# Second attention: how the negated row maxima reach the query stack, and how the value products are grouped

## The edit

The row maxima are reduced negated. One small minimum on VectorE joins the two halves of the keys, and a rounded part and its remainder are written by VectorE (phases 0 to 3, 5 and 7) or by GpSimd (the others). Four transfers per phase, issued by ScalarE, then write the parts as rows 48 and 49 of each head in the query stack. A first product takes every fourth query, so that the four numbers of one partition lie next to each other in the destination. Turns, joins, the zeroed tile and the blanking of the query rows are gone. The value products of two periods run together in every second period, and the lead of the first products is 13 periods.

```diff
 PERIODS = 8 * PH
-AHEAD = 12
+AHEAD = 13
...
+def parted_by(m):
+
+    return "pool" if m in (4, 6) or m > 7 else "dve"
...
-                q0 = qh * TILE + 128 * qt
                 for e in (1, 0):
                     rows = slice(64 * e, 64 * e + PARTS)
-                    last = mm(ps[:, bank + e, :], stack(b)[rows, 0, pr, q0:q0 + 128], stack(b)[rows, 1, pr, tile(kh)])
-                last.then_inc(sem("s1_2"), 1)
-
-            def l2_turn(m, bank):
-                pe.wait_ge(sem("zmax"), m + 1)
-                for qt in range(4):
-                    o = TILE * (m % 2) + C * qt
-                    last = nc.tensor.transpose(ps[:, bank, C * qt:C * (qt + 1)], zmax[:, o:o + C], ident)
+                    queries = stack(b)[rows, 0, pr, tile(qh)].rearrange("p (q t) -> p t q", t=4)[:, qt]
+                    last = mm(ps[:, bank + e, :], queries, stack(b)[rows, 1, pr, tile(kh)])
...
-                    pe.wait_ge(sem("p1"), freed[at["max", m, 0]])
+                    pe.wait_ge(sem("rows_in"), 64 * (m + 1))
...
-                pe.wait_ge(sem("exp2"), 2 * j + 2)
+                if j % 2 == 0:
+                    pe.wait_ge(sem("exp2"), 2 * j + 4)
...
-                if p >= 2:
+                if p >= 3 and p % 2:
+                    l2_values(p - 3)
                     l2_values(p - 2)
-                if q < PERIODS + 2:
-                    for e in range(first + 1 if q < PERIODS else ends[q - 1], ends[q]):
+                if q < PERIODS:
+                    for e in range(first + 1, ends[q]):
...
+            def max_rows(m):
+                b, pr, qh = phase(m)
+                act.wait_ge(sem("low"), m + 1)
+                if m:
+                    act.wait_ge(sem("rows_in"), 64 * m)
+                for e in range(2):
+                    for a in range(2):
+                        row = 64 * e + PARTS + a
+                        act.dma_start(stack(b)[row:row + 1, 0, pr, tile(qh)].bitcast(F32).rearrange("o (q t) -> o q t", t=4),
+                                      parts[:, m % 2, e, a, :].bitcast(F32)).then_inc(sem("rows_in"), 16)
...
+                if q % 8 == 2 and 8 < q < PERIODS + 8:
+                    max_rows(q // 8 - 1)
...
-            def maxima(m, bank):
-                w = ps[:, bank, 0:8]
-                half = slice(TILE * (m % 2), TILE * (m % 2 + 1))
-                z, zr = (a[:, half].rearrange("p (g x) -> p g x", x=64) for a in (zmax, zmaxr))
-                dve.wait_ge(sem("p1"), freed[at["first", 8 * m + 7, 0]])
-                dve.wait_ge(sem("p8"), m + 1)
-                v.tensor_reduce(w, mx[:, 16 * (m % 2):16 * (m % 2) + 16].rearrange("p (k g) -> p g k", k=2), AXIS.X, ALU.max).then_inc(sem("m16"), 1)
-                dve.wait_ge(sem("m16"), m + 1)
+            def maxima(m):
+                n, q = neg_max[:, 8 * (m % 2):8 * (m % 2) + 8], mx[:, 16 * (m % 2):16 * (m % 2) + 16]
+                dve.wait_ge(sem("p1"), 8 * m + 8)
                 if m > 1:
-                    dve.wait_ge(sem("s1_2"), taken[at["max", m - 2, 0]])
-                elif m == 0:
-                    dve.wait_ge(sem("zero_max"), 1)
-                v.tensor_scalar(zr[:, :, PARTS], w, -1.0, None, ALU.mult).then_inc(sem("zhi"), 1)
-                dve.wait_ge(sem("zhi"), m + 1)
-                v.scalar_tensor_tensor(zr[:, :, PARTS + 1], w, -1.0, z[:, :, PARTS], ALU.mult, ALU.subtract).then_inc(sem("zmax"), 1)
+                    dve.wait_ge(sem("low"), m - 1)
+                v.tensor_tensor(n, q[:, 0:8], q[:, 8:16], ALU.min).then_inc(sem("widest"), 1)
+
+            def max_parts(m):
+                n = neg_max[:, 8 * (m % 2):8 * (m % 2) + 8].rearrange("p (q e) -> p q e", e=2)
+                hi, lo = (parts[:, m % 2, :, a, :].rearrange("p e q -> p q e") for a in range(2))
+                dve.wait_ge(sem("widest"), m + 1)
+                if m > 1:
+                    dve.wait_ge(sem("rows_in"), 64 * (m - 1))
+                if m:
+                    dve.wait_ge(sem("low"), m)
+                v.tensor_copy(hi, n).then_inc(sem("high"), 1)
+                dve.wait_ge(sem("high"), m + 1)
+                v.tensor_tensor(lo, n, hi.bitcast(F32), ALU.subtract).then_inc(sem("low"), 1)
...
-                    v.tensor_reduce(mx[:, o:o + 2], ps[:, bank:bank + 2, :], AXIS.X, ALU.max).then_inc(sem("p1" if i % 8 < 7 else "p8"), 1)
+                    v.tensor_reduce(mx[:, o:o + 2], ps[:, bank:bank + 2, :], AXIS.X, ALU.max, negate=True).then_inc(sem("p1"), 1)
                     if i % 8 == 7:
-                        maxima(i // 8, bank)
-                elif kind == "max":
-                    b, pr, qh = phase(i)
-                    dve.wait_ge(sem("s1_2"), taken[e])
-                    v.tensor_tensor(stack(b)[:, 0, pr, tile(qh)], ps[:, bank, :], stack(b)[:, 0, pr, tile(qh)].bitcast(F32), ALU.add).then_inc(sem("p1"), 1)
...
-                for a in range(2):
-                    for rows in (slice(32, 64), slice(96, 128)):
-                        pool.wait_ge(sem("blank"), blanks[0]) if blanks[0] else pool.wait_ge(sem("zero_max"), 1)
-                        g.memset(stack(b)[rows, a, :, :].bitcast(F32), float(a)).then_inc(sem("blank"), 1)
-                        blanks[0] += 1
+                for rows in (slice(32, 64), slice(96, 128)):
+                    if blanks[0]:
+                        pool.wait_ge(sem("blank"), blanks[0])
+                    g.memset(stack(b)[rows, 1, :, :].bitcast(F32), 1.0).then_inc(sem("blank"), 1)
+                    blanks[0] += 1
```

More of the change, by code:

```diff
@@ L200, in l2_order @@
     order, ends = [], []
[L201 to L205, removed]
+    for r in range(PERIODS):
+        order.append(("first", r, 0))
         order += L2_JOBS.get(r, ())
         ends.append(len(order))
-    slot, done, freed, at, c, p, f = [], [], [], {}, -1, 0, 0
+    slot, done, at, c, p = [], [], {}, -1, 0
     for kind, i, k in order:
@@ L211, in l2_order @@
         c += not (loose or k)
-        p += kind in ("first", "max")
-        f += kind == "max" or kind == "first" and i % 8 < 7
+        p += kind == "first"
         slot.append(-1 if loose else slot[at[kind, i, 0]] if k else c)
         done.append(p)
-        freed.append(f)
         at[kind, i, k] = len(slot) - 1
-    return order, slot, done, freed, at, ends
+    return order, slot, done, at, ends
+def parted_by(m):
+    return "pool" if m in (4, 6) or m > 7 else "dve"
 W3 = [("wq3", C), ("wk3", C), ("wv3", C), ("wo3", C), ("lkg", C), ("lkb", C), ("aw1", 2048), ("aw2", 512),
@@ L274, in build @@
         mx = sb("mx", [C, 64])
-        mm16 = sb("mm16", [C, 16])
+        neg_max = sb("neg_max", [C, 16])
+        sb("parts", [C, 32])
+        parts = rounded("partsr", "parts", 0, [C, 32])[:, :].rearrange("p (s e a q) -> p s e a q", s=2, e=2, a=2)
         r_tab = sb("r_tab", [C, TABN])
-        zmaxr = rounded("zmaxr", "r_tab", W3N + 2048, [C, 1024])
-        zmax = zmaxr[:, :].bitcast(F32)
         r_stk = sb("r_stk", [C, 12288])
@@ L481, in build @@
         DEN, BC, HB, CEN, VAR = {20: 0, 22: 1, 24: 2, 26: 3}, {21: 0, 23: 1, 31: 2, 33: 3}, {25: 0, 28: 1}, {27: 0, 30: 1}, {29: 0, 32: 1}
-        order, slot, taken, freed, at, ends = l2_order()
+        order, slot, taken, at, ends = l2_order()
         conv_end = len(PE_TAPS) - 1
@@ L518, in _ @@
                 sp.wait_ge(sem("nlo"), b)
-                sp.wait_ge(sem("blank"), 4 if b == 1 else 12)
+                sp.wait_ge(sem("blank"), 2 if b == 1 else 6)
                 for head in range(HG):
@@ L794, in slot_free @@
                 kind, i, k = order[e]
[L795 to L798, removed]
+                if kind == "first":
+                    pe.wait_ge(sem("p1"), taken[e])
                 elif kind == "nproj":
@@ L830, in l2_entry @@
                     l2_first(i, bank)
-                elif kind == "max":
-                    l2_turn(i, bank)
                 elif kind == "proj":
@@ L1487, in l2_entry @@
                     o = 16 * (i // 8 % 2) + 8 * (i % 2) + i // 2 % 4 * 2
-                    v.tensor_reduce(mx[:, o:o + 2], ps[:, bank:bank + 2, :], AXIS.X, ALU.max).then_inc(sem("p1" if i % 8 < 7 else "p8"), 1)
+                    v.tensor_reduce(mx[:, o:o + 2], ps[:, bank:bank + 2, :], AXIS.X, ALU.max, negate=True).then_inc(sem("p1"), 1)
                     if i % 8 == 7:
-                        maxima(i // 8, bank)
-                elif kind == "max":
-                    b, pr, qh = phase(i)
-                    dve.wait_ge(sem("s1_2"), taken[e])
-                    v.tensor_tensor(stack(b)[:, 0, pr, tile(qh)], ps[:, bank, :], stack(b)[:, 0, pr, tile(qh)].bitcast(F32), ALU.add).then_inc(sem("p1"), 1)
+                        maxima(i // 8)
+                        if parted_by(i // 8) == "dve":
+                            max_parts(i // 8)
                 elif kind == "split":
@@ L1835, in _, with max_parts @@
             pool.wait_ge(sem("tt0"), HG * NU)
-            g.memset(zmax, 0.0).then_inc(sem("zero_max"), 1)
```

(22 more changed lines are left out.)

## The program it belongs to

```python
def _L2_conv_ref(x, Wq, bq, Wk, bk, Wv, bv, gamma):
    xp = jnp.pad(x, ((0, 0), (p, p), (p, p), (0, 0)), mode='reflect')
    q = _to_heads(_conv1x1(x, Wq, bq), N_HEADS)       # 8 heads of 16
    k = _to_heads(_conv1x1(xp, Wk, bk), N_HEADS)
    v = _to_heads(_conv1x1(xp, Wv, bv), N_HEADS)
    energy = jnp.einsum('bhdq,bhdk->bhqk', q, k)
    attn = jax.nn.softmax(energy, axis=-1)
    out = jnp.einsum('bhdk,bhqk->bhdq', v, attn)
    return gamma * out.reshape(...) + x
```

## Baseline

| | before |
|---|---|
| median of three runs | 526.08 us |
| span of the profiled execution | 522.8 us |
| TensorE busy | 493.7 us (94%) |
| VectorE busy | 383.4 us (73%) |
| ScalarE busy | 348.8 us (67%) |
| GpSimd busy | 116.6 us (22%) |
| row maxima, L1488 | 128 of 1222 ns, 155.1 us |
| exponentials, L1333 | 256 of 598 ns, 140.1 us |
| turns, L821 | 64 of 273 ns, first at 167.2, last at 347.2 us |
| joins, L1494 | 16 of 681 ns |

### Profiler output for the unedited kernel

The page is one execution under the profiler, slowest core; times in us unless marked ns, Lnnn a source line. Parts: engine busy times, 40 slices in busy tenths (PEclk is TensorE's granted clock), DMA queues, the critical chain, the costliest instruction groups (busy, mean ns, idle before and its releaser), DMA issues.

```text
span 522.8 us, 10651 instructions
## 1 busy us (share of the span) xinstructions
PE 493.7 (94%) x4142; PEld 274.3 (52%) x4142; DVE 383.4 (73%) x739; ACT 348.8 (67%) x671; POOL 116.6 (22%) x110
## 2 busy tenths in 40 slices
PE   5899999999998999999999999999979999799997
PEld 2676676665443343343333334335565486655785
DVE  2566766557767899969799999988437646948996
ACT  2788888988444678768688887784747535437452
POOL 4010000122599797040203000014190000000000
PEclk9999999999999799999999999999999999989999
DMA  8900000000003400024250000004000000000011
GB/s 285 408 7 2 1 3 1 2 2 3 0 0 54 69 1 2 1 40 84 35 87 2 1 2 2 1 1 181 31 4 0 2 1 1 0 0 2 1 41 40
DMA packets 5522, 18.31 MB, mean 35 GB/s; under 512 B 1632, under 2 KB 1760, under 8 KB 5088
## 3 DMA queue, kind: packets, MB, share of 16 engines
q1 hardware_dynamic: 5472, 17.63, 11.9%
HBM read 11.86 MB, written 1.05 MB: 25 GB/s over the span
## 4 chain that ended last, share of the span: by engine, by line
PE 79%; DVE 7%; ACT 6%; POOL 4%; issue 3%; DMA 1%; SPq 0%; ACTq 0%; POOLq 0%; DVEq 0%
PE ps L471 70%; PE ps L631 7%; PE ps L821 2%; POOL stk3r L1843 1%; DVE mx L1488 1%; POOL stkr L1843 1%; ACT r_p L1147 1%; ACT r_p L1149 1%; POOL r_o L1823 1%; DVE r_p L1699 1%; DVE hidlo L1782 1%; ACT r_p L1333 1%; DMA xt<-in_xT 1%; DVE r_prt L1703 1%; ACT r_p L1183 1%
## 5 line engine op out<-in xcount | busy, mean ns | idle before, releaser
L1488 DVE TENSOR_REDUCE mx<-ps 128x2 f32<-128x1024 f32 x128 | 155.1, 1222 | 18.0 <-PE ps L471 16.8
L1333 ACT ACTIVATE r_p<-ps 128x512 f32<-128x512 f32 x256 | 140.1, 598 | 40.3 <-PE ps L471 37.3
L471 PE MATMUL ps<-r_p,r_v 128*32 128x256 f32 (+3 forms) x1344 | 95.2, 369 | 0.7 <-ACT r_o L1337 0.4
L471 PE MATMUL ps<-stkr 50*128 50x512 f32 (+1 forms) x384 | 86.4, 461 | 2.4 <-DVE mx L1488 1.1
L1569 DVE CUSTOM_DVE_ANT_0 r_p<-ps,r_tab 128x209 f32<-128x209 f32 (+1 forms) x128 | 45.0, 401 | 31.6 <-PE ps L471 31.6
L471 PEld LDWEIGHTS ps<-stkr 48*128 48x128 f32 (+1 forms) x384 | 35.7, 188 | 52.0 <-ACT r_p L1333 25.0
L1175 ACT ACTIVATE r_p<-r_p,mx 128x209 f32<-128x209 f32 (+1 forms) x128 | 57.5, 486 | 6.9 <-DVE mx L1569 6.5
L471 PEld LDWEIGHTS ps<-r_p,r_v 128*32 128x32 f32 (+3 forms) x1344 | 28.2, 109 | 50.2 <-ACT r_p L1333 23.4
L631 PEld LDWEIGHTS ps<-cst,r_p 128*95 128x95 f32 (+2 forms) x320 | 35.9, 148 | 17.7 <-issue 8.5
L631 PE MATMUL ps<-cst,r_p 128*95 128x128 f32 (+2 forms) x320 | 43.8, 276 | 1.5 <-ACT r_p L1183 1.0
L1183 ACT ACTIVATE r_p<-ps 95x512 f32<-95x512 f32 (+2 forms) x48 | 28.3, 589 | 9.0 <-PE ps L631 8.7
(11 more groups left out here) (211 smaller groups left out, 781.6 us busy)
## 6 DMA issues: line engine op xcount, KB each, us to landing
r_tab<-in_tab SPq DMA_DIRECT2D x4, 836.0 KB, 13.4
r_tab<-in_w SPq DMA_DIRECT2D x1, 2688.0 KB, 10.1
stkr<-nhi SPq DMA_DIRECT2D x32, 64.0 KB, 2.4
cst<-in_cst SPq DMA_DIRECT2D x1, 1252.5 KB, 18.3
r_tab<-in_tab SPq DMA_DIRECT2D x2, 532.0 KB, 7.2
r_tab<-in_tab SPq DMA_DIRECT2D x1, 1064.0 KB, 9.9
xt<-in_xT SPq DMA_DIRECT2D x4, 256.0 KB, 6.9
stkr<-nlo SPq DMA_DIRECT2D x16, 64.0 KB, 2.4
```

Of the source, the lines that this page charges most:

```text
L471: return nc.tensor.matmul(out, lhsT, rhs, start=start, stop=stop, **kw)
L1333: nc.scalar.activation(pa2[:, u % 12, :], ps[:, l2_bank(u), :], ACT.Exp).then_inc(sem("exp2"), 1)
L1488: v.tensor_reduce(mx[:, o:o + 2], ps[:, bank:bank + 2, :], AXIS.X, ALU.max).then_inc(sem("p1" if i % 8 < 7 else "p8"), 1)
```

## Timing with the edit

Run time went up by 6.2%.

The kernel became slower: 556.18 us (median of four runs, 552.7 to 560.03) against 525.5 us (median of four), a ratio of 1.062 (95% interval 1.054 to 1.070). Medians are of all runs of a kernel, while ratios leave out runs over 1.5% above its fastest, so the two can differ a little.

The account below looks back on a forecast made before the run. VectorE (10.1 to 10.6 us a phase) and ScalarE (10.5 to 11.1) were to bound it at 10.7: 0.5 us less over about 14 phases saves 7 us, about 1 us lost at the end, a little regained at the start; 518 us, range 507 to 528.

Parts of the forecast that it names:

- the overlap: ScalarE's four transfer issues, 2.4 us a phase: about 11.1 us and the copy if none hides, 10.5 if one or two do.
- TensorE no longer binds: Second attention: without the 0.66 us turn per phase and with paired value products, TensorE stops limiting the phase.
- pairing: TensorE, value products: two periods in one run take 1.07 us, and score and value products alternate half as often.
- The slow case of the prediction: Second attention: no issue overlaps and late rows stall TensorE 1 us every phase; 12 us a phase, 537 us.
- late rows: Rows must land within six periods (7.4 us), before the second products; about as long is needed, so TensorE may wait a little.
- Small operations: VectorE: one small minimum a phase and two more operations in six of sixteen phases; with reductions 10.1 to 10.6 us.
- The removal of turn and join: Second attention: VectorE keeps reductions and small operations, 10.1 to 10.6 us a phase; TensorE loses a 0.66 us turn.

## Review

### Why the prediction was wrong

Forecast were 518 us, 507 to 528 us; measured were 556.18 us, and slower by 6.2% instead of faster. For a phase (eight periods) 10.7 us were forecast in place of 11.24, and 11.76 us were measured at full clock.

**The main cause is the issue of four transfers a phase by ScalarE.** With the same transfers issued by SyncE, between its own copies, and nothing else changed, the kernel took 533.98 us: 22.2 of the 30.7 us lost are gone. One issue takes 0.62 us of ScalarE's queue, and the four end 2.43 us after the first began. One of them overlaps an exponential; behind the others ScalarE's engine stands idle for 1.88 us in a phase at full clock, against 0.54 us where it issues nothing. TensorE then waits, and VectorE behind it; the two periods with the issues last 3.93 us instead of 2.61, a phase 11.76 us instead of 10.46. This 1.3 us in each of 15 phases would be 19.5 us, an estimate. One phase lost more: TensorE's granted clock fell to 1.2 GHz after such a wait, and the phase took 15.05 us.

**The step that failed is the overlap.** The prediction took the issue from a row of SyncE (0.59 us; measured on ScalarE 0.62) and let one or two of four hide; about one did, and its 10.5 us is the sum with one (with two it is 9.9). It then compared sums, ScalarE 10.5 to 11.1 us a phase and VectorE 10.1 to 10.6, and took 10.7 for the phase, since "TensorE no longer binds". ScalarE's sum came out near the forecast: 16 exponentials in runs of four of 2.07 us are 8.3 us, a copy 0.38 us and three issues 1.93 us, together 10.6. The phase is 11.76 us all the same, because pairing makes a loop of the engines, in which ScalarE has no slack to give and TensorE has its part. A second product (the scores whose exponential ScalarE takes) has one of three banks. Its exponential frees that bank for the third second product after it, which is the last before the values of two periods; and the next second product comes after those values. In the kernel with the transfers issued by SyncE (start us, length us, engine, line, operation, idle time before it and what ended it):

```profile
293.86 1.68 PE L471 MATMUL ps<-stkr 50*128 50x512 f32 x8
294.39 2.06 ACT L1350 ACTIVATE r_p<-ps 128x512 f32<-128x512 f32 x4 [0.55 <-PE ps L471]
...
295.04 0.18 PEld L471 LDWEIGHTS ps<-stkr 50*128 50x128 f32 x1 [0.30 <-ACT r_p L1350]
...
295.47 1.07 PE L471 MATMUL ps<-r_p,r_v 128*32 128x256 f32 x16
...
296.47 1.68 PE L471 MATMUL ps<-stkr 50*128 50x512 f32 x8
```

From the product to its exponential are 0.53 us, to the last product, whose weight load waited 0.30 us for ScalarE, 0.65, to the values 0.43 and to the next product 1.00: 2.61 us for two periods. That is more than VectorE's 2 x 1.23 and ScalarE's 2.07. A delay of ScalarE lengthens the loop; a sum of busy times for each engine cannot see this, the order of waits between them does. That the bank closes the loop is read from the kernel's waits and this timeline; no run changed the number of banks.

**The rest of the loss was in phases that no sum covered.** In the profiled runs 25.8 us more lie between the first and the last combination of maxima, 15 phases. Without turn and join a phase at full clock fell by 0.78 us (11.24 to 10.46 with the transfers on SyncE), a gain of 11.7 us; the issues cost the 19.5 us; and 18.0 us more lie in phases that are longer than the one at full clock, most of them early in the stage or at the lower clock. The slow case of the prediction, 12 us a phase and 537 us, met the phase by luck: it wanted no overlap and late rows, while one issue overlapped and the rows were in time, and it had nothing for these longer phases.

**Small operations were priced at about 0.2 us each, and in the early phases took up to 2 us.** VectorE's minimum, copy and difference, 128x8 numbers each, waited for the end of whatever GpSimd was running: 1.57, 1.01 and 2.06 us in the first two phases. TensorE then waited up to 2.43 us, and its granted clock was 0.66 in that stretch (168 to 172 us). Written as reductions of one operand they took 0.16 to 0.17 us beside the same work of GpSimd, and with the transfers on SyncE the kernel came from 533.98 to 523.49 us. So the issues and these operations together are worth 32.7 us, the whole loss of 30.7 and a little more: with both mended the kernel is 5.5 us above the forecast 518 us. The kernel before reduced, negated and split the maxima in operations that write to or read from PSUM, and none of them took longer than 0.18 us.

**Pairing was forecast as a gain for TensorE.** In the kernel before, pairing alone cost 0.9% (530.93 us): the step of 2.61 us was there with contiguous queries as well. In the changed kernel it was a gain after all: without it the kernel took 589.01 us. But at full clock a phase without it took 11.91 to 11.97 us, only 0.2 us more; nearly all of the gain goes with the granted clock, 0.947 in the mean with the pairing and 0.860 without. Why the clock falls more without it is not shown.

**Strided weight loads were not priced.** A first product (queries against keys, whose row maxima VectorE takes) now takes every fourth query, and its weight load took 307 to 308 ns in the mean at full clock instead of 185. With single-period values this binds TensorE at 1.356 us a period. With rows issued by SyncE and single-period values, contiguous queries in place of strided ones took the kernel from 550.55 to 520.43 us and a phase at full clock from 10.85 to 9.94 us. With paired values two periods take 2.61 us with strided and with contiguous queries, so at full clock the loop hides it.

**What was right.** The removal of turn and join is worth what was said for VectorE alone: with contiguous queries, single values and SyncE's issues a phase is 9.94 us, eight reductions and one minimum, though in a kernel that shifts each query by another query's maximum. The late rows, feared as a second wait, were hardly a cost: they landed 2.0 us after their issue, and one wait of 2.1 us in the whole stage was put down to them.

What stays open: the clock's share of the loss by itself. It fell after waits of TensorE, and no run held it at one level, so its cost is counted with the waits that came before it. An estimate of its size: with two levels, a mean of 0.947 is about 58 us at the lower one, against 14 us for the 0.987 of the kernel before; if the 44 us between were all periods that take 4.07 us for two instead of 2.61, they would be 16 us of the loss. The gains of the experiments do not add up for the same reason.

### What to carry to other kernels

Price the issue of a transfer at the engine that issues it, and give it to an engine that nobody waits for; four issues on an engine inside a loop of waits cost 1.3 of their 2.43 us in every phase here. Follow one buffer around the engines before adding up busy times: with three banks and long runs on one engine, the loop was longer (2.61 us) than the work of VectorE (2.46) or of ScalarE (2.07) in it. Look what runs on GpSimd beside a small operation of VectorE before pricing it by its size. A layout that makes a transfer convenient can be paid again at each read of it, here at 128 strided pairs of weight loads.

### What the runs showed of the hardware

- A copy, minimum or difference between SBUF tiles on VectorE waited for the end of GpSimd's running operation, and ended within 0.03 us of it (1.57, 1.01 and 2.06 us for 128x8). The Trainium skill, page "SBUF — State Buffer", section "Who interferes with whom", says the same: a VectorE instruction with two SBUF inputs contends with a GpSimd instruction that reads SBUF, and one in a two-port mode, which a copy can enter, contends with GpSimd; the one that comes first holds the shared port pair, the other blocks fully, and a `tensor_reduce` never contends on trn2. The traces agree where VectorE came second, with 0.17 us for the reductions; the other order is not shown.
- A weight load of 48x128 numbers took 308 ns with a step of four float32 numbers, 185 ns with step one. The Trainium skill, page "SBUF — State Buffer", section "Door 1: The DMA port swizzle (why `[64,N]` ≈ `[32,N]`)", has lines of 16 bytes in SBUF and a penalty for each access to a new line; a step of 16 bytes meets a new line every time, and the trace agrees in direction. The same paragraph lets one stride for free up to 4 fp32; a step of exactly four was not free here. No run here tried other steps.
- Transfers of 2 KB in pieces of 16 bytes took about as long to issue on ScalarE's queue (0.62 us in the median) as on SyncE's (0.60 us), where 64 KB copies took 0.59 us, and landed in 2.0 us.
- The granted clock fell from 2.4 to 1.2 GHz after TensorE had waited 1.08 us for ScalarE (322 to 326 us of the kernel after), and returned about 10 us later, at 336.5 us, TensorE having run without a gap in between.
